# Rows of the query and key stacks in DRAM scratch ordered by dimension, part and head

**Profile.** How to read it: one execution, slowest core, us unless ns; L and a number is a source line. 1 busy time by engine, 2 the same in 40 slices (tenths; PEclk the granted TensorE clock), 3 DMA queues, 4 the chain that set the end, 5 groups by cost and what they waited for, 6 DMA issues and landing times.

```text
span 2015.7 us, 36730 instructions
## 1 busy us (share of the span) xinstructions
PE 1776.8 (88%) x11912; PEld 1541.8 (76%) x11912; DVE 1477.6 (73%) x4543; ACT 1054.9 (52%) x2216; POOL 633.0 (31%) x775
## 2 busy tenths in 40 slices
PE   2578888888888874499999999999999999999994
PEld 1467777777777763488888888888888888888883
DVE  2588888888888873377776887776878766777654
ACT  1578787778877862334444354443444433444322
POOL 5355566665566542221211122110222201111000
PEclk9789998988998976699999999999999999999996
DMA  4999999999999943443535456353564534555315
GB/s 126 186 200 214 222 221 204 210 217 207 211 231 203 187 102 125 158 136 121 194 116 167 147 190 227 132 159 124 192 221 158 183 115 158 172 165 175 109 49 182
DMA packets 241388, 343.34 MB, mean 170 GB/s; under 512 B 20912, under 2 KB 185904, under 8 KB 239152
## 3 DMA queue, kind: packets, MB, share of 16 engines
q1 hardware_dynamic: 241200, 341.01, 62.8%
HBM read 231.88 MB, written 109.05 MB: 169 GB/s over the span
## 4 chain that ended last, share of the span: by engine, by line
PE 56%; DVE 1%; DMA 1%; SPq 1%; POOL 1%; ACT 0%; issue 0%; DVEq 0%; ACTq 0%
PE e_y L954 6%; PE e_y L953 6%; PE e_y L952 6%; PE e_g L935 6%; PE e_g L936 6%; PE e_g L937 6%; PE e_u L935 6%; PE e_u L937 6%; PE e_u L936 6%; PE e_beside L972 2%; PE e_beside L994 2%; POOL e_xlo L1127 1%; SPq L875 0%; DMA y<-e_cy 0%; PE e_beside L979 0%
## 5 line engine op out<-in xcount | busy, mean ns | idle before, releaser
L1100 ACT ACTIVATE e_hh<-e_g 128x512 f32<-128x512 f32 x256 | 153.1, 598 | 531.8 <-PE e_g L937 531.7
L1277 DVE TENSOR_TENSOR e_hh<-e_u,e_hh 128x512 f32<-128x512 f32 x256 | 176.7, 690 | 285.2 <-PE e_u L937 284.4
L514 ACT ACTIVATE a_prob<-a_negs,a_negmax 128x128 f32<-128x128 f32 x1024 | 326.1, 394 | 78.2 <-DVE a_negmax L592 78.0
L1121 POOL TENSOR_TENSOR e_xr<-e_xf,e_xr 128x256 fp32r<-128x256 f32 x128 | 110.4, 893 | 646.2 <-ACT e_xr L1023 646.2
L953 PE MATMUL e_y<-e_wlo,e_hhi 128*128 128x256 f32 x1024 | 289.7, 283 | 0.0
L954 PE MATMUL e_y<-e_whi,e_hlo 128*128 128x256 f32 x1024 | 289.5, 283 | 0.0
L952 PE MATMUL e_y<-e_whi,e_hhi 128*128 128x256 f32 x1024 | 288.7, 282 | 0.7 <-DVE e_hlo L1283 0.6
L1191 DVE TENSOR_TENSOR e_wlo<-e_stage,e_whi 128x1024 fp32r<-128x1024 f32 x192 | 243.9, 1271 | 6.2 <-ACT e_whi L1017 6.1
L592 DVE CUSTOM_DVE_ANT_0 a_negs<-a_score,a_far 128x128 f32<-128x128 f32 x1024 | 233.9, 284 | 0.3 <-issue 0.3
L1017 ACT ACTIVATE e_whi<-e_stage 128x1024 fp32r<-128x1024 f32 x192 | 202.0, 1053 | 41.6 <-DMA e_stage<-wu 41.6
L601 DVE TENSOR_TENSOR a_pT<-a_pT_ps,a_pT 128x512 f16<-128x512 f32 x256 | 176.3, 689 | 55.3 <-ACT a_pT L522 53.9
(11 more groups left out here) (140 smaller groups left out, 3690.3 us busy)
## 6 DMA issues: line engine op xcount, KB each, us to landing
e_stage<-wg SPq DMA_DIRECT2D x64, 512.0 KB, 6.2
e_stage<-wu SPq DMA_DIRECT2D x64, 512.0 KB, 5.4
e_stage<-wd SPq DMA_DIRECT2D x64, 512.0 KB, 5.3
k_scratch<-a_kx SPq DMA_DIRECT2D x192, 128.0 KB, 4.9
q_scratch<-a_qx SPq DMA_DIRECT2D x192, 128.0 KB, 2.5
a_qs<-q_scratch SPq DMA_DIRECT2D x128, 192.0 KB, 6.8
a_kb<-k_scratch SPq DMA_DIRECT2D x128, 192.0 KB, 7.2
rows_in<-e_gx SPq DMA_DIRECT2D x16, 1024.0 KB, 4.0
```

The source lines that it names most:

```text
L514: end = nc.scalar.activation(prob[:, u % 4, h, :], negs[:, u % 2, h, :], ACT.Exp, scale=-1.0, bias=negmax[:, u % 2, h:h + 1])
L1277: nc.vector.tensor_tensor(hh[:, t % 2, :], u_ps[t % 2][:], hh[:, t % 2, :], ALU.mult).then_inc(hh_ready, 1)
```

**Starting point.**

| what | value |
|---|---|
| time, median of 3 (lowest, highest) | 2012.51 us (2011.91, 2014.81) |
| the profiled execution: its own time, its span | 2017.43 us, 2015.7 us |
| mean granted TensorE clock | 0.936 of full speed |
| busy over the span: PE, DVE, ACT, POOL | 88%, 73%, 52%, 31% |
| stores to the q and k scratch | 192 + 192, of 128 KB each |
| loads from the q and k scratch | 128 + 128, of 192 KB each |

**Computes.**

```python
q = (layernorm(x) @ Wq.T + bq).reshape(B, S, 16, 16)
k = (y @ Wk.T + bk).reshape(B, S, 16, 16)
score = einsum('bqhd,bkhd->bhqk', q, k) / sqrt(16) + (1 - mask) * -1e9
out = einsum('bhqk,bkhd->bqhd', softmax(score), v)      # then @ Wo.T + bo, gated, added to x
# then: layernorm, expert choice (8 experts, top 32 tokens of each sequence), gated FFN, added
```

**Patch.** The scratch tensors become [2, 2, 16 dimensions, 3 parts, 2 heads, 4 pairs, 512 tokens], and the columns of the q and k weights are put in the order dimension, head, pair. A part is then stored by one transfer from 128 partitions instead of two from 64. A q load fills partitions 0 to 95 with both heads; a k load of one head fills every second of these 96 partitions. The matmuls contract 96 rows instead of 128, and the query tiles are no longer zeroed at the start.

```diff
+ROWS = 2 * 3 * DH
+STORES = DC * 3
+LOADS = DC * 3
-        write_v = {n: dram.rearrange("g c e n d j t -> g c n e (d j) t") ...}
-        read_v = {n: dram.rearrange("g c e n d j t -> g c e (n d) j t") ...}
+        write_v = {n: dram.rearrange("g c d n e j t -> g c n d (e j) t") ...}
+        read_q = q_dram.rearrange("g c d n e j t -> g c (d n e) j t")
+        read_k = k_dram.rearrange("g c d n e j t -> g c e (d n) j t")
...
                 for ch in range(DC):
+                    sp.dma_start(raw(qs[half][0:ROWS, ch]), read_q[g % 2, ch][:, :, t]).then_inc(spread[half], 16)
                     for e in range(2):
-                        rows = slice(e * 64, e * 64 + 3 * DH)
-                        sp.dma_start(raw(qs[half][rows, ch]), read_v["q"][g % 2, ch, e][:, :, t]).then_inc(spread[half], 16)
-                        sp.dma_start(raw(kb[half][rows, ch, :, e, :]), read_v["k"][g % 2, ch, e][:, :, t]).then_inc(spread[half], 16)
+                        sp.dma_start(raw(kb[half][e:ROWS:2, ch, :, e, :]), read_k[g % 2, ch, e][:, :, t]).then_inc(spread[half], 16)
...
                         for n, x in enumerate(STACK[name]):
-                            for e in range(2):
-                                sp.dma_start(write_v[name][r % 2, i, n, e], raw(tile[e * 64:(e + 1) * 64, i, x])).then_inc(stored, 16)
+                            sp.dma_start(write_v[name][r % 2, i, n], raw(tile[:, i, x])).then_inc(stored, 16)
...
             for i in range(2):
-                nc.gpsimd.memset(qs[i][:].bitcast(F32), 0.0)
                 nc.gpsimd.memset(kb[i][:].bitcast(F32), 0.0)
...
-                    end = nc.tensor.matmul(score_ps[...], qs[half][:, ch, j, t], kb[half][:, ch, j, :, t],
+                    end = nc.tensor.matmul(score_ps[...], qs[half][0:ROWS, ch, j, t], kb[half][0:ROWS, ch, j, :, t],
...
-    q_dram = nc.dram_tensor("q_scratch", [2, DC, 2, 3, DH, 4, T], F32, kind="Internal").ap()
-    k_dram = nc.dram_tensor("k_scratch", [2, DC, 2, 3, DH, 4, T], F32, kind="Internal").ap()
+    q_dram = nc.dram_tensor("q_scratch", [2, DC, DH, 3, 2, 4, T], F32, kind="Internal").ap()
+    k_dram = nc.dram_tensor("k_scratch", [2, DC, DH, 3, 2, 4, T], F32, kind="Internal").ap()
...
-    by_pair = np.arange(D).reshape(DC, 4, 2, DH).transpose(0, 2, 3, 1).reshape(D)
+    by_pair = np.arange(D).reshape(DC, 4, 2, DH).transpose(0, 3, 2, 1).reshape(D)
```

More of the change, by code:

```diff
@@ L223, in attention @@
         xln_v = xln_dram.rearrange("(g b) p d -> g p b d", b=GB)
-        write_v = {n: dram.rearrange("g c e n d j t -> g c n e (d j) t") for n, dram in (("q", q_dram), ("k", k_dram))}
-        read_v = {n: dram.rearrange("g c e n d j t -> g c e (n d) j t") for n, dram in (("q", q_dram), ("k", k_dram))}
+        write_v = {n: dram.rearrange("g c d n e j t -> g c n d (e j) t") for n, dram in (("q", q_dram), ("k", k_dram))}
+        read_q = q_dram.rearrange("g c d n e j t -> g c (d n e) j t")
+        read_k = k_dram.rearrange("g c d n e j t -> g c e (d n) j t")
         STACK = {"q": (0, 1, 0), "k": (0, 0, 1)}
@@ L273, in spread_half @@
             def spread_half(g, half):
-                sp.wait_ge(q_stored, 192 * (g + 1))
-                sp.wait_ge(k_stored, 192 * (g + 1))
+                sp.wait_ge(q_stored, 16 * STORES * (g + 1))
+                sp.wait_ge(k_stored, 16 * STORES * (g + 1))
                 if g:
@@ L308, in step @@
                             for half in range(2):
-                                sp.wait_ge(spread[half], 16 * 8 * (r - 1))
+                                sp.wait_ge(spread[half], 16 * LOADS * (r - 1))
                         sp.wait_ge(split, r * 2 + i + 1)
                         for n, x in enumerate(STACK[name]):
-                            for e in range(2):
-                                sp.dma_start(write_v[name][r % 2, i, n, e], raw(tile[e * 64:(e + 1) * 64, i, x])).then_inc(stored, 16)
+                            sp.dma_start(write_v[name][r % 2, i, n], raw(tile[:, i, x])).then_inc(stored, 16)
                 if s == 9 and 0 <= r < G:
@@ L408, in scores @@
                 if u % (U // 2) == 0:
-                    pe.wait_ge(spread[half], 16 * 8 * (g + 1))
+                    pe.wait_ge(spread[half], 16 * LOADS * (g + 1))
                 if u >= 2:
@@ L413, in scores @@
                     j = (m % 2) * 2 + i
-                    end = nc.tensor.matmul(score_ps[u % 2][:, 2 * i:2 * i + 2, :], qs[half][:, ch, j, t], kb[half][:, ch, j, :, t],
+                    end = nc.tensor.matmul(score_ps[u % 2][:, 2 * i:2 * i + 2, :], qs[half][0:ROWS, ch, j, t], kb[half][0:ROWS, ch, j, :, t],
                                            start=True, stop=True)
@@ L533, in read @@
                     if g:
-                        act.wait_ge(k_stored, 192 * g)
+                        act.wait_ge(k_stored, 16 * STORES * g)
                     nc.scalar.activation(kx[:, i, 0, :], ps[:], ACT.Identity, bias=bqk[:, 1, i:i + 1]).then_inc(khi_ready, 1)
@@ L538, in read @@
                     if g:
-                        act.wait_ge(q_stored, 192 * g)
+                        act.wait_ge(q_stored, 16 * STORES * g)
                     nc.scalar.activation(qx[:, i, 0, :], ps[:], ACT.Identity, bias=bqk[:, 0, i:i + 1]).then_inc(qhi_ready, 1)
```

**Predicted.** In attention PE was busy 175 of 200 us and DMA at 0.98, PE waiting mostly for POOL's second normalisation. About 10 us at the start and 3 us in steady rounds off 2012.5 gave 1999.5, predicted as 2000 us, range 1986 to 2012.

**Effect.** The edit saved 0.83% of the run time.

| | before | after |
|---|---|---|
| median, us (lowest to highest) | 2012.76 (2011.91 to 2014.81) | 1996.53 (1995.47 to 1996.99) |
| ratio, 95% interval | | 0.9917 (0.9900 to 0.9934) |
| the profiled execution: its own time, its span | 2017.43, 2015.7 | 1996.2, 1994.5 |
| mean granted TensorE clock | 0.936 | 0.94 |

The change takes 16.2 us away.

What follows compares the result with a forecast made beforehand.

Steps and rivals of the forecast that it cites:

- Zeroing the query tiles no longer: At the start, POOL's 1.81 + 1.80 us ahead of the first input load's flags go: about 3.6 us leave the chain.
- Fewer stores before the first scores: At the start, half of the first group's 24 stores need 7.6 us less of the queue; 5 us taken as saved.
- Two loads fewer at the same queue time each: At the start, two loads fewer for the first group, at the same cost each, give 1.3 us.
- Steady rounds: In attention's steady state, 3 us come back of PE's 5.6 us of waits for key loads after the first.
- I expect the DMA engines to be as busy as before: In the steady state, bytes and contiguous pieces stay the same, so the DMA share stays as before, 0.98.
- The strongest way to the other side: In steady rounds, DMA engines lack room; 5% slower transfers add some 30 us, total about 2030 us; slower had chance 0.11.

**Why the prediction was right, and where a step of it missed.**

The main cause is that the first two groups of attention wait for SyncE's queue, which needs about 0.6 us for each store, and half as many stores free it sooner. It is worth about 10 us of the 16.2: 9.7 us between the kernel before and one that had only the new stores and the new order in DRAM (2003.2 us), and 10.2 us lost when the new kernel's stores were again split in two, by even and odd partitions (2006.7 us). It is the count more than the data: twelve 8 KB transfers added in each group cost 5 to 8 us (2003.9 us; 7.8 more than the kernel of the next sentence, which ran on the same chip). And it is the start: with the stores split only from the third group on, the kernel took 1996.0 us, no more than without a split. Part of the gain comes by TensorE's clock. From the first scores to the first second normalisation the same matmuls kept PE busy 64.6 us before and 61.4 us after, at a granted clock of 0.90 and 0.96. The forecast had no term for this.

**Zeroing the query tiles no longer: predicted 3.6 us.** The mechanism holds. With the zeroing put back alone, the first input load was issued 3.6 us later, the first stores began 4.2 us later and the first scores 3.0 us later. The total was 5.3 us higher (2001.8 us). The other 2.3 us lie right behind the first scores, where the granted clock was 0.92 instead of 0.96. PE's one wait for the first normalised input was 28.8 us before and is 24.6 us after.

**Fewer stores before the first scores: predicted 5 us.** The mechanism and the size were right. The 24 stores took 15.2 us and the 12 take 9.1, and from the first store to the first load's issue it was 17.1 us and is 12.2, 4.9 less. The 256 KB stores are not always issued at 0.63 us, since the last ones wait for their data, as the prediction had allowed.

**Two loads fewer at the same queue time each: predicted 1.3 us. The size came out, but not for the reason given.** The queue does issue the first half's loads in 3.9 us where it was 5.2. But the cost of a load is not the same in every layout: with the loads put back to eight in each half, at rows 0 to 47 and 64 to 111, it took no longer for the eight (3.8 us) than for the six (3.9). So the count alone doesn't make the 1.3 us, and that they matched was in part luck. What the loads in their old rows did cost lay in the landing, 7.1 to 7.7 us after their issue instead of 5.4 to 5.7, and the first scores came 3.5 us later. Of that 1.4 us showed in the total, beyond the zeroing, which is less than that comparison can tell from nothing. Together, stores and loads took 7.4 us off PE's wait for the first group, 21.2 to 13.8 us, where 6.3 were forecast.

**Steady rounds, predicted 3 us of the 5.6 us of later waits for key loads.** This is the term that was too small, and it was put in the wrong place. That wait was not spread over steady rounds; it was a single wait of 5.57 us, at 104.8 us, for the second group. In that round PE has as yet no output projection and no second normalisation to work on, and it reached the scores before the queue had stored and loaded the group: from the first k store to the last load's issue the queue took 23 us, and after the change 17. The whole wait went. Waits for key loads fell by 13.0 us in all, 26.8 to 13.8. The forecast, 13 us in total, was 3 us short of 16.2.

**"I expect the DMA engines to be as busy as before": wrong.** The share of 200 to 400 us fell from 0.98 to 0.75. The premise was that the bytes and the lengths of the contiguous pieces stay the same. It holds for the bytes, for the 2 KB that a store takes from each partition and for the pieces of the loads, but not for the DRAM side of the stores: that was one piece of 128 KB and is 16 pieces of 16 KB. Most of the fall came from the loads: with the new stores but the loads in the old rows the share was 0.91. There a load of 48 neighbouring rows kept the engines busy longer than one of 96 rows, or of every second of them, for the same bytes. That kernel also has eight loads in a half instead of six, but twelve more stores in a group left the share at 0.73 and 0.78. The Trainium skill's page "SBUF — State Buffer", in the section "Door 1: The DMA port swizzle (why [64,N] ≈ [32,N])", puts partitions 0 to 63 on 8 of 16 ports and 64 to 127 on the other 8; by that rule each old transfer had half of the ports. The direction of these shares agrees, but stores put back to 64 neighbouring partitions left the share at 0.73. The time does not follow from the share: 0.91 against 0.75 was worth 1.4 us.

**The strongest way to the other side rested on a share of 0.98 as "no room": that reading was wrong too.** Before, the core moved 215 GB/s at 0.98, and after, 210 GB/s at 0.75. In the full rounds no wait of PE ended on a transfer, neither before nor after. PE was busy there for 528 us of some 624, and its largest wait is for the second normalisation, 59.6 us before and 59.2 us after. So neither the queue nor the DMA engines set the round. From the first wait for the second normalisation to the last, one of which falls in each full round, before takes 625.4 us, after 622.9, and the other kernels 621.6 to 623.0.

What stays open: why the kernel before needs 2.5 us more for its full rounds than after; one profile of it can't tell this from chance. Why the clock behind the first scores is lower in some kernels was not tried either. Nor was the old store, 64 neighbouring partitions into one contiguous piece, tried in the new order, since that order has no such piece. The sizes leave little for it, though: splitting the stores by even and odd partitions (10.2 us) and putting loads and zeroing back (6.6 us) add up to 16.8 us, against the 16.2 measured for the whole change.

**What to carry to other kernels.**

Count the transfers that one queue has to issue before the first dependent work can start, and cost each at the queue's measured time for a transfer of its kind. Here a store held it for 0.53 to 0.63 us from 8 KB to 256 KB, and a load of 192 KB for 0.60 us in one layout and 0.44 us in another. Merging them pays there and in the rounds right behind, and nothing once full rounds hide the queue. A busy share of the DMA engines near 1 is no proof of a limit: ask first which wait of the bottleneck engine ends on a transfer. When a start-up wait goes, compare the granted clock behind it as well: part of the gain, or of the loss, can lie there.

**What the runs showed of the hardware.**

- Nearly the same traffic, 208 to 215 GB/s in 200 to 400 us, kept the DMA engines busy for a share of 0.98 before, 0.91 with the new stores and the old loads, and 0.73 to 0.81 in the kernels with the new loads. Two kernels that are alike in this stretch (stores split by even and odd partitions in all groups, or from the third on) gave 0.78 and 0.81, so the last range says nothing of the number of transfers.
- Stores split by even and odd partitions and stores split at partition 64, both 128 KB in rows of 2 KB, differ by 3.2 us in the total (2006.7 and 2009.9 us) and in the first 24 stores (15.3 and 17.2 us). The DRAM side differs too, 64 pieces of 2 KB against 8 of 16 KB, and the slower one has the larger pieces. Which side causes it was not tried.
- A load of 192 KB held SyncE's queue for 0.60 us in the kernel before (one every 0.65 us) and for 0.44 us (one every 0.49 us) where it fills the same rows from the new order in DRAM, and landed no sooner (6.8 and 7.2 us from issue before, 7.1 and 7.7 there). What the queue's time depends on was not tried.
- The granted clock from the first scores to the first second normalisation was 0.96 after and in the kernel whose stores are split from the third group on, 0.90 before, 0.92 in the kernels with the zeroing put back, and 0.87 to 0.88 in those with 24 transfers for each group's stores. The same 500 matmuls kept PE busy for 61.4 to 66.0 us.
- A store of 8 KB holds SyncE's queue no shorter than one of 256 KB (0.59 and 0.53 us).
- The matmul over 96 rows shows the same pace as over 128: pairs of score matmuls take 0.48 us in both traces where nothing holds them up.
